# A macaron block with linear attention: the next slab's first product placed before this slab's last one

## What was changed

The code of A moves into a function `a_finish`, which `fat_phase` can call back after each evacuation. Slab 0 does A at its start, as before. For all slabs but the last, A of the next slab is now emitted after the statistics for C and before C's product; after each of A's blocks up to three steps of C's quantization are emitted, and what is left of them comes after A. C's quantized tiles go to the four buffers `vsl` (which held v) instead of the one `xq`, and their transposes come after A, all four together, since A and C share `xqT`.

```diff
-        def fat_phase(scratch, lhsT_fn, evac_fn, lhsT_ready_sd):
+        def fat_phase(scratch, lhsT_fn, evac_fn, lhsT_ready_sd, pump_fn=None):
...
                     evac_hist[pg * TPS + t] = evac_fn(t, pg, bank[:, 0:256], td)
+                    if pump_fn is not None:
+                        pump_fn()
...
+        def a_finish(gg, pump_fn=None):
+            xsf = slabs[gg % 2]
+            bits_vd = pref.pop(gg)
+            trs = []
+            for t in range(TPS):
+                trs.append(transpose_tile(
+                    aq_slot(t), None, src_ready_vd=bits_vd[t],
+                    dest4_fn=lambda ic0, t=t: xqT[t][:, ic0 * 128:(ic0 + 4) * 128]
+                    .rearrange("p (i c) -> p i c", c=128)))
+
+            def evacA(t, pg, bank_ap, td):
+                p.wait("vector", "TD", td)
+                vd = v_op("scalar_tensor_tensor",
+                          xsf[t][:, pg * 256:(pg + 1) * 256], bank_ap,
+                          combos[:, 4 + t:5 + t],
+                          xsf[t][:, pg * 256:(pg + 1) * 256], ALU.mult, ALU.add)
+                return ("VD", vd)
+            fat_phase(s_f, lambda t, ic: xqT[t][:, ic * 128:(ic + 1) * 128],
+                      evacA, trs, pump_fn=pump_fn)
...
-            bits_vd = pref.pop(g)
-            tr_sds = []
-            for t in range(TPS):
-                tr_sds.append(transpose_tile(
-                    aq_slot(t), None, src_ready_vd=bits_vd[t],
...
+            if g == 0:
+                a_finish(0, pump_fn=None)
...
             stats_finish(with_beta=True)
+
+            cgens = [None]
+
+            def c_steps():
+                cvds = []
+                for t in range(TPS):
+                    p.wait("vector", "TD", tr_state["last_td"])
+                    for _ in quant_bits_gen(t, xs[t], vsl[t]):
+                        yield
+                    cvds.append(res[0])
+                    yield
+                cgens[0] = cvds
+
+            cg = c_steps()
+
+            def cpump():
+                for _ in range(3):
+                    if next(cg, "DONE") == "DONE":
+                        break
+            if g + 1 < NSL:
+                a_finish(g + 1, pump_fn=cpump)
+            while next(cg, "DONE") != "DONE":
+                pass
+            cvds = cgens[0]
+            tr_sds = []
             for t in range(TPS):
-                vdq = quant_bits(t, xs[t])
+                p.wait("scalar", "TD", p.cnt["TD"])
                 tr_sds.append(transpose_tile(
-                    xq, None, src_ready_vd=vdq,
+                    vsl[t], None, src_ready_vd=cvds[t],
                     dest4_fn=lambda ic0, t=t: xqT[t][:, ic0 * 128:(ic0 + 4) * 128]
                     .rearrange("p (i c) -> p i c", c=128)))
```

## The program it belongs to

```python
x = x + 0.5 * ffn(layernorm(x), weight)          # product A
x = x + attn(layernorm(x), Wq, Wk, Wv, Wg, Wo)   # V, q/k/g, recurrence, O
x = x + 0.5 * ffn(layernorm(x), weight)          # product C

def ffn(x, weight):                              # x: 2048 wide, weight 2048 x 2048
    alpha = maximum(mean(abs(weight)), 1e-8)
    w_q = clip(round(weight / alpha), -1, 1)
    beta = maximum(max(abs(x), axis=-1) / 127, 1e-8)
    x_q = clip(round(x / beta), -127, 127)
    return einsum('bsi,oi->bso', x_q, w_q) * alpha * beta
```

## Where the time went without the edit

| | |
|---|---|
| time before, median of 2 runs | 9423.87 us (9311.36 to 9536.37) |
| profiled execution, its own time | 9277.79 us |
| its span on the slowest core (cores 0 to 7: 9118.0 to 9276.2) | 9276.2 us |
| TensorE busy (matmul) | 4508.8 us, 49% |
| VectorE busy | 4351.5 us, 47% |
| ScalarE busy | 2452.1 us, 26% |
| chain that ended last: TensorE, VectorE, DMA, ScalarE | 39%, 36%, 10%, 7% |
| idle time of TensorE ahead of the transposes of `xq` | 1242.6 us, 1225.0 of it until VectorE wrote `xq` |

### One profiled run, no edit

One profiled execution on the slowest core, in us unless ns is written; L12 is line 12 of the kernel. 1 busy time (PEld: TensorE's weight loads), 2 busy tenths in 40 slices (PEclk: granted clock), 3 DMA queues, 4 the chain that ended last, 5 costly groups with the idle time before them and its releaser, 6 DMA issues.

```text
span 9276.2 us, 90910 instructions; the slowest of 8 cores (9118.0 to 9276.2 us)
## 1 busy us (share of the span) xinstructions
PE 4508.8 (49%) x30210; PEld 2941.5 (32%) x30210; DVE 4351.5 (47%) x5155; ACT 2452.1 (26%) x3840; POOL 219.3 (2%) x408
## 2 busy tenths in 40 slices
PE   0003843387343862357522873437623683427752
PEld 0002422263132531244212631325212542325342
DVE  5511156612755238432576137552485326561356
ACT  0211232213322232223232132222323133222312
POOL 0000000000000000000000000000000000000000
PEclk9999765588556875578656885668856796668866
DMA  6497310143012320133101430123201430113211
GB/s 190 113 288 197 102 35 16 37 121 102 8 37 69 108 68 0 37 100 112 34 9 37 130 100 7 37 73 105 68 0 37 109 116 21 37 53 109 75 37 55
DMA packets 956780, 693.85 MB, mean 75 GB/s; under 512 B 118656, under 2 KB 929664, under 8 KB 941984
## 3 DMA queue, kind: packets, MB, share of 16 engines
q1 hardware_dynamic: 923136, 520.15, 20.2%
q0 software_dynamic: 33184, 167.88, 6.2%
HBM read 620.84 MB, written 83.89 MB: 76 GB/s over the span
## 4 chain that ended last, share of the span: by engine, by line
PE 39%; DVE 36%; DMA 10%; ACT 7%; issue 6%; DVEq 1%; ACTq 0%; SPq 0%; POOL 0%; POOLq 0%
PE pj L217 36%; DVE uw L208 13%; DVE S L208 8%; DVE st L208 3%; ACT xqT L212 3%; DMA fat<-s_f 3%; ACT y L212 2%; PE pT L337 2%; DVE bq L208 2%; DVE mtile L208 2%; DVE mnx L208 2%; DVE qs L208 2%; DVE y L208 1%; DMA fat<-s_o 1%; DVE Asb L208 1%
## 5 line engine op out<-in xcount | busy, mean ns | idle before, releaser
L217 PE MATMUL pj<-xl2T,hw 128*128 128x512 bf16 x6144 | 1596.4, 428 | 323.1 <-ACT sg L212 257.8
L217 PE MATMUL pj<-fat,xqT 128*128 128x256 bf16 x12288 | 1434.1, 282 | 196.2 <-DMA fat<-s_f 138.9
L217 PEld LDWEIGHTS pj<-fat,xqT 128*128 128x128 bf16 x12288 | 1237.3, 101 | 392.6 <-issue 213.1
L208 DVE SCALAR_TENSOR_TENSOR uw<-bq,uw 128x1024 f16<-128x1024 f16 (+1 forms) x704 | 1067.5, 1516 | 83.5 <-DVE uw L208 3.3
L217 PEld LDWEIGHTS pj<-xl2T,hw 128*128 128x128 bf16 x6144 | 653.2, 108 | 1226.1 <-issue 791.1
L208 DVE TENSOR_SCALAR gb<-gb 128x512 f32<-128x512 f32 x128 | 54.7, 427 | 1365.4 <-ACT gb L212 1365.4
L337 PE MATMUL pT<-identt,xq 128*128 128x128 bf16 x512 | 69.8, 303 | 1242.6 <-DVE xq L208 1225.0
L212 ACT ACTIVATE bq<-uw,bias 128x1024 f16<-128x1024 f16 x512 | 587.7, 1148 | 246.6 <-DVE uw L208 245.8
L217 PE MATMUL pj<-v,fat 32*128 32x128 bf16 x2048 | 302.6, 299 | 554.6 <-DVE S L208 554.6
L217 PE MATMUL pj<-S,xqT 128*32 128x128 bf16 x512 | 107.4, 287 | 853.7 <-DVE S L208 606.3
L217 PE MATMUL pj<-fat,xl2T 128*128 128x256 bf16 x4096 | 488.9, 286 | 55.3 <-DMA fat<-s_v 54.4
(11 more groups left out here) (134 smaller groups left out, 5056.0 us busy)
## 6 DMA issues: line engine op xcount, KB each, us to landing
hw<-s_qkg SPq DMA_DIRECT2D x256, 768.0 KB, 6.6
fat<-s_f SPq DMA_DIRECT2D x256, 512.0 KB, 5.6
fat<-s_v SPq DMA_DIRECT2D x128, 512.0 KB, 5.4
fat<-s_o SPq DMA_DIRECT2D x128, 512.0 KB, 5.4
out<-ost POOLq DMA_DIRECT2D x256, 128.0 KB, 3.4
s_qkg<-y SPq DMA_DIRECT2D x48, 512.0 KB, 9.8
ost<-fw POOLq DMA_DIRECT2D x16, 1024.0 KB, 6.1
qs<-fw POOLq DMA_DIRECT2D x16, 1024.0 KB, 6.2
```

The costliest lines, as they stand in the source:

```text
L208: return p.emit("vector", lambda e, a=args, k=kw: getattr(e, meth)(*a, **k), inc="VD")
L217: e.matmul(o, l, r, start=s0, stop=s1, tile_position=t, skip_group_check=sk),
```

## Timing with the edit

New time over old: 0.9758, so faster.

The changed kernel took 9102.8 us, the median of 11 runs (8951.27 to 9248.64); the kernel before took 9313.32 us beside it, the median of 10 (9158.21 to 9536.37). The ratio is 0.9758 with a 95% interval of 0.9692 to 0.9824, that is 2.4% less time (1.8% to 3.1%).

What follows compares the result with a forecast made beforehand. VectorE's quantization, then TensorE alone, were taken to bound each slab's end; the 280 us stretch becomes 262, 18 us less at 7 boundaries, about 125 us (1.3%). Likeliest 9240 us, below 9299 from the median; range 9100 to 9390.

Steps and rivals of the forecast that it cites:

- the gain of the last slab: Last slab: it keeps its order, and its gathered transposes cost about what the vanished waits gave.
- two terms of the sum for a boundary: Boundary between slabs: A's transposes 12, weights 8, block 0 about 2 us; quantization 121 us plus 7 for evacuations.
- the level of the times: Whole kernel: 9240 us likeliest, since the lower time of before, 9311, and the profiled 9278 lie below their median.
- where it acts, and that no work goes: Slab boundary: A goes under C's quantization, nothing is removed; about 18 us less at each of 7 boundaries.
- the steps run out half way: A's blocks: 40 steps gone after 14 of 32 blocks; 16 left at 1.9 us each, 30 us.
- C behind A: After A at a boundary: C's transposes in a row 12 us, weights 7, C's product 63.
- The other side: A's tail: low clock doubles its 30 us, each boundary loses 12 us, near 9508 us; slower by over 2%: chance 0.08.

## Afterwards

### Why the prediction was right in its mechanism and wrong in its size

The prediction named the right mechanism. What failed in it are sizes: the gain of the last slab, put at nothing, two terms of the sum for a boundary, and the level of the times.

**The main cause.** At each of the seven boundaries 24.3 us went (323.9 to 299.6 us from the end of O to the next slab's normalization), and 11 us in the last slab. Three parts make it up, taken apart by two runs. With C's quantized tiles in four buffers and their transposes gathered, A still after C, the boundary took 314.7 us: 9.2 us come from the waits of VectorE that went (its quantization took 117.8 us in place of 126.8). With A moved ahead of C's quantization as well, but with no steps between its blocks, it took 309.3: 5.4 us more, from A's place. A's first evacuation, which had come 23.6 us after C's last one, then came 17.7 us after the end of the statistics, because A's transposes start while these still run, and the wait for its first weights is 6.25 us in place of 8.40. With the steps handed out, 299.6: 9.7 us come from the hiding of half of A. They are what is left of 26 us (A took 55.7 us, and 29.6 of it now stand alone): the evacuations between the steps make the quantization 6.8 us longer (118.1 to 124.9), and C's transposes and first weights, now behind A with nothing beside them, cost 8.2 us more (21.2 us to C's first evacuation in place of 13.0). Over seven boundaries that is 64 + 38 + 68 = 170 us. So the hiding, the visible aim of the diff, is two fifths of the gain at the boundaries. With one step after each block in place of three, all of A was hidden, and the boundary took 270.2.

**Right: where it acts, and that no work goes.** The prediction said that A goes under the quantization and that nothing is removed. VectorE's busy time is 4351.0 us (4351.5 before), and the rest of the slabs takes 5706 us in all (5714 before).

**Right: the steps run out half way.** It said that the 40 steps, three after each block, would be gone after 14 of A's 32 blocks, and that 16 would be left, 30 us. Measured: 256 matmuls, 16 blocks, in 28.11 us after the last step. With one step after each block none was left over, and the boundary fell by a further 29.4 us to 270.2.

**Right: C behind A.** Transposes, weights and C were put at 12 + 7 + 63 = 82 us after A's end; from A's last to C's last evacuation they took 3964.57 - 3882.51 = 82.1. That it fits so well is partly luck: 17.2 us to C's first matmul for 12 + 7, and 64.8 from there for 63, two errors that cancel.

**Wrong: "its gathered transposes cost about what the waits gave".** This was said of the last slab. They cost nothing there: 232.0 us from O's end to C's end became 220.9, 8.7 of these 11 us in the quantization, where the waits had been; the three other runs whose last slab is ordered in this way took 222.6 to 225.3. Seen in the timeline of the last slab after the change:

```profile
8830.46 1.26 ACT L212 COPY xqT<-pT 128x512 bf16<-128x512 bf16 x2
8831.19 1.26 PE L337 MATMUL pT<-identt,v 128*128 128x128 bf16 x8 [72.41 <-ACT xqT L212]
...
8837.76 1.26 ACT L212 COPY xqT<-pT 128x512 bf16<-128x512 bf16 x2 [0.20 <-PE pT L337]
...
8843.85 1.23 DVE L208 TENSOR_SCALAR v<-qs 128x2048 bf16<-128x2048 f32 x1
...
8858.14 0.48 DVE L208 SCALAR_TENSOR_TENSOR ost<-pj,combos,x1b 128x256 f32<-128x256 f32 x1 [13.05 <-PE pj L217]
```

The copies of the first three tiles are done by 8839.0, under the 15 us in which VectorE takes the last bits alone, and C's first evacuation follows the last quantized tile after 13.05 us, as before (13.14 us). The Trainium skill, "Trainium Architecture — The Big Picture" (Inside one NeuronCore), says that each engine has its own stream of instructions, tied to the others only by semaphores. The trace agrees: TensorE, which the first tile's data would have let go on, waited 72.41 us for copies that stood behind other work in ScalarE's stream.

**Wrong: two terms of the sum at a boundary.** The prediction had 262 us from the end of the statistics to the end of the two products where 280 stood. Measured on the third slab it is 254.4 (from 33.8 us after O's end, where the quantization began before, to 288.2), so 7.6 us less.

- Transposes, weights and first block of A, put at 22 us, took 18.2 (the first step began 52.0 us after O's end, before it 33.8). The first eight transposes were done while the statistics ran, the others began at 3707.70, 2.4 us before the statistics' end, and the wait for A's first weights was 6.16 us in place of 8.46.
- Quantization with the evacuations between the steps, put at 128 us, took 124.6 (3853.01 - 3728.37). The four tiles were priced by the first one, 30.2 us, which holds a load of ScalarE's table of 1.28 us (in the first tile VectorE waits 2.75 us for ScalarE's first part, in the second 1.47); before, all four took 126.7 us, of which 9.4 were waits (75.1 us in 24 waits over the kernel, three a slab), so 29.3 a tile.

In the mean of the boundaries 24.3 us went where 18 were forecast. Seven times these 6.3 us, 44, and the 11 of the last slab are the difference between the forecast 125 us and the 181 (170 + 11) measured at the boundaries and in the last slab. The price of one tile and of one wait for weights had been carried to all of them.

**Wrong: the level.** 9240 us was counted from times of before around 9311. These were high: of the cores of the profile before, four took only 9118.0 to 9133.7 us where the slowest took 9276.2, and beside the changed kernel the one before went down to 9158.21 (median 9313.32). The changed kernel took 9102.8. Like with like 194 us went in place of the 125 forecast, which is half of the 137 us by which 9240 was too high; the other half is the level. The forecast saving of 1.3% lies outside the measured 1.8% to 3.1%.

**The other side did not come.** The fear was that A's matmuls, started and stopped by VectorE, would keep the low clock in their tail. They had it between the steps and lost it at once after them. Windows of the changed kernel, core 4, the first between the steps and the second on the tail (busy us of TensorE, weight loads, VectorE, ScalarE, GpSimd; granted clock; DMA):

```profile
3731.00:3849.00 118.00, 42.14 (x193) 26.59 (x192) 103.87 (x86) 45.54 (x40) 0.00 (x0) 0.61 0.10 27
3853.00:3882.00 29.00, 28.11 (x256) 24.98 (x256) 8.23 (x18) 0.00 (x0) 0.00 (x0) 0.99 0.41 110
```

A block took 3.57 us between the steps and 28.11 / 16 = 1.76 us in the tail. Between the steps the slow block cost nothing, since TensorE then stood 4.7 to 7.2 us waiting for VectorE anyhow.

### What to carry to other kernels

When one engine's steps are laid between another's blocks, count both: 40 steps at three a block last for 14 of 32 blocks, and the rest of the blocks stands alone; at one a block the same work took 29.4 us less at each boundary. Look beside the overlap for the waits that a new buffer takes away: four buffers in place of one gave 9.2 us at each boundary, as much as the overlap did in the end. The work that is gathered so is free only as long as it finds a stretch in which its engines have nothing else to do: behind A's lone blocks C's transposes came into the open, 8.2 us at each boundary. And price a repeated item by the mean of its repeats, not by the first one, which may hold a table load as it did here.

### What the runs showed of the hardware

How finely the steps were handed out set TensorE's clock. With three steps after a block, gaps of 4.7 to 7.2 us lie between the blocks, the granted clock was 0.61 in the mean, and a block took 3.57 us, twice the 1.76 us at 0.99, as at the lower of the two levels, 1.2 GHz. With one step after a block the gaps were mostly 1.35 to 1.89 us (0.24 to 2.42), the clock was 0.97, nearly the higher level, 2.4 GHz, and most blocks took 1.91 us. Windows and timeline of the kernel with one step after each block, core 2:

```profile
3676.00:3774.00 98.00, 56.41 (x448) 43.63 (x448) 87.56 (x83) 32.14 (x28) 0.00 (x0) 0.97 0.24 65
```

```profile
3681.24 1.91 PE L217 MATMUL pj<-fat,xqT 128*128 128x256 bf16 x16 [1.35 <-DVE x1b L208]
```

The Trainium skill, "TensorE: Matmul & The Clock Gate" (A second HAM failure mode: psum-queue depth-cycling), says of another kernel that short idle times between groups of matmuls, as it cycles through its PSUM banks, make the clock swing between its levels. Here the clock was low where the waits for a bank were 4.7 to 7.2 us long, and hardly fell where they were at most 2.42 us. It had been expected that the low clock might set the pace of A with one step after each block, at 5 us a boundary; the clock did not stay low, and the cost did not come.
